# One reciprocal per pair of heads instead of two, from pair 8 on

**Profiler page.** How to read it: one execution, slowest core, us unless ns; L and a number is a source line. 1 busy time by engine, 2 the same in 40 slices (tenths; PEclk the granted TensorE clock), 3 DMA queues, 4 the chain that set the end, 5 groups by cost and what they waited for, 6 DMA issues and landing times.

```text
span 248.1 us, 6213 instructions; the slowest of 8 cores (245.3 to 248.1 us)
## 1 busy us (share of the span) xinstructions
PE 236.3 (95%) x2261; PEld 217.4 (88%) x2261; DVE 199.1 (80%) x624; ACT 181.5 (73%) x504; POOL 157.8 (64%) x224
## 2 busy tenths in 40 slices
PE   8699999999999979999999999999999999999894
PEld 6478888998899979999999999999999999888794
DVE  3565789888797897989797989899778989898742
ACT  3337978988889856889776677788675777886651
POOL 3244569898876888767754696757636567663442
PEclk9999999999999979999999999999999999999999
DMA  6899999800000000000000100000001000000011
GB/s 143 201 201 254 235 243 281 256 31 3 0 4 0 4 0 0 3 1 3 3 0 0 46 4 0 1 3 3 0 3 43 4 0 3 0 0 4 0 45 45
DMA packets 9641, 12.83 MB, mean 52 GB/s; under 512 B 989, under 2 KB 7690, under 8 KB 9610
## 3 DMA queue, kind: packets, MB, share of 16 engines
q1 hardware_dynamic: 9258, 12.40, 19.6%
q10 hardware_dynamic: 352, 0.02, 0.1%
HBM read 11.34 MB, written 1.08 MB: 50 GB/s over the span
## 4 chain that ended last, share of the span: by engine, by line
PE 69%; DVE 11%; ACT 9%; DMA 4%; issue 3%; POOL 2%; SPq 0%; DVEq 0%
PE ps L579 44%; PE ps L748 8%; PE ps L715 8%; PE ps L732 5%; ACT prob L1117 4%; DVE prob L1421 4%; DMA wqk_raw<-w_qk 4%; DVE pT L1429 2%; POOL prob L495 2%; PE ps L638 1%; DVE qk L1397 1%; ACT qk L1103 1%; DVE heads L1457 1%; PE ps L646 1%; PE ps L622 1%
## 5 line engine op out<-in xcount | busy, mean ns | idle before, releaser
L495 POOL TENSOR_TENSOR prob<-prob,inv 128x510 f32<-128x510 f32 x63 | 64.2, 1038 | 38.4 <-DVE inv L1435 38.2
L1117 ACT ACTIVATE prob<-prob,neg_top 128x255 f32<-128x255 f32 x128 | 63.4, 501 | 3.3 <-DVE neg_top L1421 3.2
L1124 ACT ACTIVATE pT<-ps 128x512 fp32r<-128x512 f32 x64 | 34.8, 596 | 30.5 <-PE ps L732 30.3
L1421 DVE CUSTOM_DVE_ANT_0 prob<-ps,bias 128x255 f32<-128x255 f32 x128 | 47.4, 420 | 5.9 <-PE ps L715 5.0
L579 PE MATMUL ps<-xnT,wqk_hi 128*128 128x256 f32 x256 | 49.1, 290 | 0.6 <-DVE qk L1397 0.5
L579 PEld LDWEIGHTS ps<-xnT,wqk_hi 128*128 128x128 f32 x256 | 39.6, 190 | 2.9 <-DVE qk L1397 0.7
L1429 DVE TENSOR_TENSOR pT<-ps,pT 128x512 fp32r<-128x512 f32 x64 | 41.7, 684 | 0.0
L748 PE MATMUL ps<-pT,v 128*128 128x256 f32 x248 | 37.4, 286 | 2.0 <-DVE pT L1429 1.8
L748 PEld LDWEIGHTS ps<-pT,v 128*128 128x128 f32 x248 | 32.8, 189 | 3.5 <-DVE pT L1429 2.5
L579 PE MATMUL ps<-xnT,wqk_lo 128*128 128x256 f32 x128 | 35.7, 281 | 0.0
L715 PE MATMUL ps<-qk 64*128 64x256 f32 x384 | 31.8, 299 | 0.0
(11 more groups left out here) (168 smaller groups left out, 467.7 us busy)
## 6 DMA issues: line engine op xcount, KB each, us to landing
bias<-bias_rows SPq DMA_DIRECT2D x8, 384.0 KB, 13.9
wqk_raw<-w_qk SPq DMA_DIRECT2D x2, 512.0 KB, 8.7
wv_raw<-w_v SPq DMA_DIRECT2D x2, 512.0 KB, 13.1
wqk_raw<-w_qk SPq DMA_DIRECT2D x4, 256.0 KB, 13.0
wo_raw<-w_o SPq DMA_DIRECT2D x2, 512.0 KB, 14.3
xt<-x_cols SPq DMA_DIRECT2D x3, 256.0 KB, 6.5
wg_raw<-w_gate SPq DMA_DIRECT2D x1, 768.0 KB, 15.0
wu_raw<-w_up SPq DMA_DIRECT2D x1, 768.0 KB, 15.9
```

Of the source, the lines that this page charges most:

```text
L495: pool.tensor_tensor(pr, pr, by, ALU.mult).then_inc(prob_done, 1)
L1117: ex = act.activation(pr, pr, ACT.Exp, bias=neg_top[:, g % 2, hh, t:t + 1], scale=-1.0, accum_out=total[:, g % 2, hh, t:t + 1])
L1124: act.activation(transposed(0, half), transposed_in(half), ACT.Copy).then_inc(pT_hi, 1)
L1421: ins = dve.tensor_tensor_reduce(prob[:, g % 2, hh, t, 0:S], ps[:, bank_s[hh], t * T:t * T + S], falling(2 * g + hh, WINDOW - 1 - b0), -Q_ ...
```

**Starting point.**

| what | before |
|---|---|
| time, median of 3 runs | 249.01 us (248.71 to 249.85) |
| the profiled execution: its own time, and its span on the slowest core | 249.92 us, 248.1 us |
| TensorE matmul busy | 236.3 us (95%) |
| TensorE weight load busy | 217.4 us (88%) |
| VectorE busy | 199.1 us (80%) |
| ScalarE busy | 181.5 us (73%) |
| GpSimd busy | 157.8 us (64%) |
| granted clock, span of each core | 0.991 to 1.000 of full, 245.3 to 248.1 us |

**Computes.**

```python
h = gelu(other @ W1 + readout @ W2 + b)                  # tokens: 255 of width 256
h = h + attention(layernorm(h))                          # 16 heads of 64, T5 position bias
h = h + ffn(layernorm(h))                                # silu(gate) * up, hidden 768

# attention, per batch and head:
scores = einsum('bhqd,bhkd->bhqk', q, k) * scale + bias
attn   = softmax(scores, axis=-1)                        # exp, sum, divide by the sum
a      = einsum('bhqk,bhkd->bhqd', attn, v)
return concat_heads(a) @ o_w.T
```

**Modification.**

`inverse` waits for the exponentials of one head and makes the reciprocals of its two columns. The new `inverses` waits for those of both heads, makes one reciprocal of the pair's four columns, and raises the semaphore `inv_done` by two at once. It is used for pairs 8 to 30; the first 8 pairs and the last pair keep the two calls. It stands where the second call stood, behind the other work of the step.

```diff
+                def inverses(batch, g):
+                    dve.wait_ge(exp_done, count(H, batch, 2 * g + 1))
+                    dve.reciprocal(inv[:, g % 2].rearrange("p h t -> p (h t)"),
+                                   total[:, g % 2].rearrange("p h t -> p (h t)")).then_inc(inv_done, 2)
+
...
-                    if pair(G - 1) and G > 1:
+                    if pair(G - 1) and G > 1 and (G <= PAIRS or pair(G - 1) == LAST_PAIR):
                         inverse(*pair(G - 1), 0)
                     if g == 2 and nxt and i != 1:
                         layer_sums(0, i + 1, gelu_done)
...
-                    if pair(G - 1) and G > 1:
+                    if pair(G - 1) and G > 1 and (G <= PAIRS or pair(G - 1) == LAST_PAIR):
                         inverse(*pair(G - 1), 1)
+                    elif pair(G - 1) and G > 1:
+                        inverses(*pair(G - 1))
```

**Forecast.** The prediction took TensorE to set the pace from pair 8, with GpSimd's multiplications on the chain near the end. It summed 0.8 + 0.75 + 0.3 - 0.1 to about 1.7 us slower: 250.7 us, range 249.3 to 252.0.

**After the run.** Change in run time: +2.0%.

| what | before | after |
|---|---|---|
| time, median of 4 runs each, taken together | 248.86 us | 253.87 us |
| ratio of the times, 95% interval | | 1.0197 (1.017 to 1.0225) |
| span of the profiled execution, median of the 8 cores | 246.05 us | 250.75 us |
| VectorE busy, slowest core | 199.1 us | 198.9 us |

The change makes the kernel 5.0 us slower. The loss is in the predicted direction, and the time lies above the predicted range.

What follows compares the result with a forecast made beforehand.

Steps and rivals of the forecast that it cites:

- TensorE sets the pace from pair 8 on: From pair 8; between 128 and 182 us the chain of waits holds only TensorE's matmuls and transposes.
- a saved VectorE instruction is worth little: From pair 8 on, VectorE has idle time where TensorE sets the pace, so saving its instructions gains little.
- 23 times 0.16 us: VectorE work taken out by the change: 23 reciprocals of about 0.16 us each.
- The late multiplication costs where it ends behind the transposes' need: GpSimd's two multiplications, 2.04 us together, start later; what counts is whether they end before the transposes need them.
- Pair 22 waits 0.2 us: Pair 22: multiplications end near 170.9 us, the second head's eight transposes are due at 170.7, a wait of about 0.2 us.
- 170.48 us: Pair 22: the time at which the prediction had the transposes start.
- The middle costs 0.8 us: Steps of the three batches ahead of the end: waits for late multiplications estimated at 0.8 us together.
- the other pairs at 0 to 0.2 us: Other steps with work between the two reciprocals (layer sums, output, gating): 0 to 0.2 us lost each.
- Steps with nothing between have room: Steps without other work between the two reciprocals: room enough for the later multiplications.
- Pair 29 puts 0.75 us straight into the chain: Near the end: the reciprocal moves from 213.14 to 213.89 us, and the chain through GpSimd's multiplications grows 0.75 us.
- Pair 30 adds 0.3 us: Pair 30, behind pair 29, has gating between its reciprocals and may add 0.3 us.
- VectorE's shorter list gives back 0.1 us: Stretches where VectorE is on the chain: some 0.1 us of saved VectorE time set against the loss.

**Why the direction was right and the size wrong.**

The main cause of the 5.0 us: the single reciprocal comes too late for GpSimd. Before, the first head's block was multiplied while ScalarE was still at the second head's exponentials and VectorE at other work; now both multiplications (2.04 us together) start only after both. With two reciprocals kept but put at the late place behind the late wait, the kernel took 252.06 us against 248.78, and the stretches between transposes grew by 3.83 us where the full change has 4.40.

The prediction added 0.8 us in the middle, 0.75 at pair 29 and 0.3 at pair 30, less 0.1 for VectorE, to 1.7 us. The stretches between transposes grew by 4.4 us. Of the 2.7 us between the two (0.05 of it is rounding) the middle makes 1.7, pair 30 makes 0.7, pair 29 makes 0.1, and the 0.1 us of VectorE that did not come makes the rest. Of the other 0.6 us of the 5.0, 0.3 lies in the start of the program, which the change does not touch, and 0.3 was not placed.

Point by point, what the prediction said and what the runs showed:

- **TensorE sets the pace from pair 8 on, and a saved VectorE instruction is worth little: right for most pairs, wrong at pair 10.** With the merge in eleven pairs that have room the ratio was 1.0001 (0.9966 to 1.0037). But the rows that the prediction rested on began at 128 us. At pair 10, near 84 to 89 us, the chain of waits of the kernel before goes through VectorE and then through GpSimd's multiplications, and there a shorter VectorE instruction did count. The size of the saving was too high as well. I counted 23 times 0.16 us, but two reciprocals back to back take 0.23 us and the merged one 0.18.
- **The late multiplication costs where it ends behind the transposes' need: right as a mechanism.** From GpSimd's start to the first of the 16 transposes a pair needs about 1.9 us; what is missing from that is the loss. Pair 18 with 1.88 us lost 0.04; with 1.50 us (its predecessor left alone) it lost 0.41.
- **Pair 22 waits 0.2 us: the term was mis-sized, it lost 0.52.** I took 170.48 us, where the chain of waits lets the transposes begin, as their start. A piece of the chain begins where the piece before it ends, and the timeline of the kernel before has the same 16 transposes 0.16 us earlier:

```profile
170.32 0.65 PE L732 MATMUL ps<-ident,prob 64*128 64x64 f32 x16
```

I also let the merged reciprocal start as promptly as the old one; it starts 0.11 us after the sums are ready and the old one 0.03.

- **The middle costs 0.8 us: this is the step that failed; it was 2.5 us (pairs 9 to 26).** I put the other pairs at 0 to 0.2 us without reading each pair's room. Pair 14, the twin of 22, lost 0.52, pairs 17 and 25 lost 0.38 and 0.39.
- **"Steps with nothing between have room": wrong.** In the kernel before, GpSimd started 2.10 us ahead of the transposes at pairs 16 and 24, which is 0.2 us more than the 1.9 us that are needed. They lost 0.22 us each, and lost nothing when the first reciprocal kept its own wait.
- **Pair 29 puts 0.75 us straight into the chain: right, measured 0.85.** Of that, 0.09 us is the later start of the merged reciprocal.
- **Pair 30 adds 0.3 us: mis-sized, measured 1.02.** Its sums of the second head and the gating end nearly together, so the first multiplication moves by a full microsecond, and here TensorE already waited 0.3 us for GpSimd in the kernel before. With only pairs 29 and 30 merged the kernel took 250.78 us, +2.0, of which I had forecast about half.
- **VectorE's shorter list gives back 0.1 us: nothing of it was seen.** What did come back is 0.75 us at pair 10, by a way that the diff does not show. The cast on GpSimd that used to begin 0.06 us ahead of VectorE's small `over` instruction now begins behind it, and `over` takes 0.17 us instead of 0.78; that makes 0.6 us. The other 0.15 us is the delay of pair 9, which disappears in a wait that TensorE has there anyway.

The ledger: late pairs cost 5.1 us (pair 10 taken with the 0.78 us that it loses when that gain is absent), 0.75 us comes back, and 4.4 us is left. With the first reciprocal moved behind the other work but keeping its own wait, the pairs lost 2.7 us, so the place alone makes that much; waiting for the second head makes another 1.9, and the later start behind the merged instruction about 0.6. At pair 30 place and wait overlap, so this split depends on the order in which the two are added.

The two kinds of dependence between pairs, a paid delay that gives the next pair room and a hidden gain, are why the loss could not be summed from one pair at a time in the full change's trace. The kernel that merged only the 14 pairs which looked free still lost 1.6 us by its trace.

**What to carry to other kernels.**

Merging two small instructions merges their waits too. Ask first which engine the earlier of the two releases, and how long before its need that engine finishes, for each place where the pattern repeats, in the timeline and not in the chain of waits. Where a trace shows no loss at a place behind a loss, the loss may be covered: take the first one away before calling the second free.

**What the runs showed of the hardware.**

- VectorE's tensor_scalar of 128x6 from SBUF to SBUF took 0.78 us when it began 0.06 to 0.07 us behind a GpSimd cast of 0.82 us, and 0.17 to 0.19 us when it began ahead of it, on all eight cores (the first in the kernel before, the second in the kernel after and with pair 9 alone merged). The Trainium skill, page "SBUF — State Buffer", section "Who interferes with whom", says that VectorE and GpSimd share a pair of SBUF ports as an exclusive lock, which tensor_scalar can take in its two-port modes, and that the second to ask is fully blocked. The trace agrees: the blocked instruction ends at 84.65 us, the cast at 84.63. In the kernel that merged 14 pairs it began 0.09 to 0.12 us behind the cast and took 0.73 to 0.75 us, so it again ended just behind it.
- Two reciprocals that do not depend on each other, of two columns, back to back, take 0.23 us, one of four columns 0.18 us (0.16 where neither waited, with 0.21 for the two), so the second instruction is worth about 0.05 us and not the 0.16 us that its own row shows.
- Where VectorE was idle before it, the merged reciprocal started 0.11 us after the last sum, the separate ones 0.03 us, on all cores. In the kernel after, the wait is a separate step of VectorE's queue of 0.02 us, 23 times; in the kernels with two-column reciprocals alone there is no such step at the wait. What makes the merged form get it stays open; the forms differ in columns and in the semaphore raised by two.

The chain of the kernel after, at pair 29, for the last point:

```profile
215.74 0.03 issue
215.76 0.02 DVEq L1439
215.79 0.05 issue
```
